# Attention and ternary FFN on eight cores: twelve instead of eight key tiles of the probabilities transposed by DMA, and loads released one by one

**Profile.** One profiled execution on the slowest core, in us unless ns is written; L12 is line 12 of the kernel. 1 busy time (PEld: TensorE's weight loads), 2 busy tenths in 40 slices (PEclk: granted clock), 3 DMA queues, 4 the chain that ended last, 5 costly groups with the idle time before them and its releaser, 6 DMA issues.

```text
span 2569.9 us, 37509 instructions; the slowest of 8 cores (2550.8 to 2569.9 us)
## 1 busy us (share of the span) xinstructions
PE 2487.4 (97%) x13344; PEld 1232.3 (48%) x13344; DVE 1258.8 (49%) x2081; ACT 1105.2 (43%) x1032; POOL 387.7 (15%) x484
## 2 busy tenths in 40 slices
PE   5987999999999999899999999999999999999999
PEld 3543455555555555455555444444444444444444
DVE  3454266665665655566666233766766760101011
ACT  4665233333333333457777202544554553323241
POOL 0000000000000000000000001455455450000000
PEclk9998999999999999999999999999999999999999
DMA  9732765647567657745555667446556559867581
GB/s 221 208 115 97 156 124 111 126 82 128 116 124 73 130 114 142 175 107 90 118 109 98 142 137 155 85 83 120 108 101 118 107 104 224 183 138 152 99 174 48
DMA packets 254293, 323.92 MB, mean 126 GB/s; under 512 B 146592, under 2 KB 188064, under 8 KB 250912
## 3 DMA queue, kind: packets, MB, share of 16 engines
q0 software_dynamic: 42752, 163.60, 35.5%
q1 hardware_dynamic: 72736, 99.18, 13.4%
q10 hardware_dynamic: 138624, 58.74, 12.4%
HBM read 358.68 MB, written 63.44 MB: 164 GB/s over the span
## 4 chain that ended last, share of the span: by engine, by line
PE 82%; DMA 6%; DVE 4%; ACT 3%; issue 3%; ACTq 1%; DVEq 0%; POOL 0%; POOLq 0%; SPq 0%
PE sc L557 13%; PE pa L398 11%; PE sc L624 11%; PE pa L394 8%; PE pa L557 5%; PE pa L624 4%; PE pav L473 4%; PE sc L421 4%; DMA AR<-AR 3%; PE pa L494 3%; PE sc L398 3%; PE sc L533 3%; PE pav L557 3%; PE pa L511 3%; PE pav L428 2%
## 5 line engine op out<-in xcount | busy, mean ns | idle before, releaser
L1066 ACT ACTIVATE AR<-AR 128x2048 f16<-128x2048 bf16 (+1 forms) x192 | 360.0, 1907 | 294.1 <-DMA AR<-wd 203.3
L398 PE MATMUL pa<-AR 128*128 128x512 bf16 x1536 | 357.2, 379 | 0.0
L557 PE MATMUL sc<-AR 128*128 128x512 f16 x1552 | 341.3, 379 | 0.0
L749 DVE CUSTOM_DVE_ANT_0 sc<-sc,MASK 128x1920 f32<-128x1920 f32 x128 | 277.0, 2164 | 110.9 <-PE sc L421 107.7
L1050 ACT COPY AR<-pav 128x1024 bf16<-128x1024 bf16 x95 | 96.1, 1012 | 497.7 <-PE pav L428 477.4
L624 PE MATMUL sc<-AR 128*128 128x512 bf16 x1280 | 286.5, 379 | 0.0
L1041 ACT ACTIVATE AR<-sc,smx 128x2176 bf16<-128x2176 f32 x128 | 265.9, 2077 | 21.1 <-DMA AR<-AR 14.8
L394 PE MATMUL pa<-AR 128*128 128x512 bf16 x1152 | 270.5, 381 | 0.0
L557 PEld LDWEIGHTS sc<-AR 128*128 128x128 f16 x1552 | 151.9, 98 | 183.1
L930 DVE TENSOR_TENSOR AR<-AR,SIL 128x512 f32<-128x512 f32 x32 | 22.0, 688 | 396.7 <-ACT SIL L1142 396.7
L398 PEld LDWEIGHTS pa<-AR 128*128 128x128 bf16 x1536 | 142.4, 98 | 149.4
(11 more groups left out here) (121 smaller groups left out, 2875.5 us busy)
## 6 DMA issues: line engine op xcount, KB each, us to landing
AR<-wg POOLq DMA_DIRECT2D x64, 512.0 KB, 6.3
AR<-wu POOLq DMA_DIRECT2D x64, 512.0 KB, 7.6
AR<-wd POOLq DMA_DIRECT2D x64, 512.0 KB, 7.3
AR<-x_tm ACTq DMA_DIRECT2D x16, 1024.0 KB, 6.7
d_v<-AR SPq DMA_DIRECT2D x24, 512.0 KB, 5.4
d_k<-AR SPq DMA_DIRECT2D x24, 512.0 KB, 8.8
AR<-d_k POOLq DMA_DIRECT2D x16, 768.0 KB, 10.0
AR<-d_v POOLq DMA_DIRECT2D x16, 768.0 KB, 7.5
```

The costliest lines, as they stand in the source:

```text
L398: mm = e.matmul(bank, AR[:, w0:w0 + 128], tokens(0, b if kind == "k" else 4 + b, k), start=(k == 0), stop=(k == DC - 1))
L557: mm = e.matmul(BANK[m % 8], f16(w0 + k * 128, 128), a[:, k], start=(k == 0), stop=(k == 7))
L749: chain(e.tensor_tensor_reduce(SC[:, 128:2048], SC[:, 128:2048], MASK[:, 128 * t + 128:128 * t + 2048], -SCALE, 3e38, ALU.add, ALU.min, sm ...
L1066: e.sign(out, AR[:, w0:w0 + 2048]).then_inc(s_sign, 1)
```

**Timings so far.**

- median of 3 runs: 2571.52 us (2571.21 to 2595.68)
- profiled execution, its own time: 2571.74 us
- its span (slowest core): 2569.9 us
- spans of the 8 cores: 2550.8 to 2569.9 us
- TensorE busy: 2487.4 us (97%)
- VectorE busy: 1258.8 us (49%)
- ScalarE busy: 1105.2 us (43%)
- transposes on TensorE (L428): x1344, of which 9 x 128 = 1152 for the probabilities
- DMA transposes (L1058): x128
- chain that ended last: PE 82%, DMA 6%, DVE 4%, ACT 3%

**Computes.**

```python
def reference(x, Wq, Wk, Wv, Wo, W_g, W_u, W_d):      # x: (2, 4096, 2048) f32
    xn = layernorm(x)
    q, k, v = (xn @ W).reshape(b, s, 16, 128) for W in (Wq, Wk, Wv)
    scores = einsum('bqhd,bkhd->bhqk', q, k)
    # masked where key > query, or query - key >= 2048
    attn = softmax(where(mask, -inf, scores) / sqrt(128))
    ctx = einsum('bhqk,bkhd->bqhd', attn, v).reshape(b, s, 2048)
    att = ctx @ Wo
    xq = activation_quant(rms_norm(xn))               # 8 bits, one scale per token
    p = silu(xq @ sign(W_g).T) * (xq @ sign(W_u).T)   # hidden size 8192
    return x + att * silu(p @ sign(W_d).T)
```

**Modification.** Twelve tiles instead of eight go by the DMA, and TensorE takes four and then one instead of eight and then one. Nothing else of attention is moved. The eight loads of quantized tokens, each issued with `s_pg` at 208 before, wait for 208 to 215 one by one. The first eight loads of FFN weights, released at 200 (four of them) and 212 (four), are released at 200, 203, 206, 209, 212, 214, 216 and 218, and the values of head 11 are loaded after the first of them instead of after the fourth.

```diff
-DT = 8
-PARTS = [(8, 16), (16, 17)]
+DT = 12
+PARTS = [(12, 16), (16, 17)]
...
                     if 208 <= u < 216:
                         i = u - 208
-                        e.wait_ge(s_pg, 208)
+                        e.wait_ge(s_pg, u)
                         e.dma_start(out=AR[:, xn_col(i):xn_col(i) + 2048], in_=d_xq[i]).then_inc(s_xqt, 16)
...
                 m = n - 8
                 if m < 0:
-                    e.wait_ge(s_pg, 200 if n < 4 else 212)
+                    e.wait_ge(s_pg, (200, 203, 206, 209, 212, 214, 216, 218)[n])
...
                 else:
-                    for n in range(4):
+                    load_weights(0)
+                    load_values(a + 3)
+                    for n in (1, 2, 3):
                         load_weights(n)
-                    load_values(a + 3)
                     load_keys(a + 4)
```

**Outcome.** Change in run time: +1.1%.

The changed kernel took 2602.61 us in the median of 6 runs (2594.09 to 2617.25), the kernel before 2573.74 us beside it. The ratio is 1.011, with a 95% interval of 1.0074 to 1.0146: 1.1% slower, where 1.5% faster was forecast.

What follows compares the result with a forecast made beforehand. TensorE was taken to set the time where the probabilities are made. From 2571.5 us, 28 us for transposes and 9 us for staggered loads were subtracted, giving 2534 us, range 2525 to 2552.

Steps and rivals of the forecast that it cites:

- the whole gain that was forecast: Whole kernel: 28 us from fewer TensorE transposes and 9 us from staggered loads, taking 2571.5 to 2534 us.
- TensorE bounds the stretch: Where the probabilities are made, 600 to 800 us: TensorE busy 197.9 of 200 us, so removed work shortens the kernel directly.
- Four transposes per row tile are worth 28 us: TensorE's queue: one transpose costs about 0.056 us; four of them, 0.22 us, 128 times, give 28 us.
- Staggered loads give back 9 us: Near 1058.62 us: spreading token and weight loads returns most of an 8.00 us TensorE wait and 2 us of slow matmuls.
- What is added is hidden: DMA transposes, half as much again each: landing in 7 to 8 us stays hidden before exponentials two tiles later.
- a tile period: Some 8.4 us per tile; the exponentials needing a DMA transpose come more than one such period later.
- one issue of 13.28 us: At 1058.62 us a DMA transpose's issue held ScalarE's queue, delaying the copy behind it; TensorE stood for 8.00 us.
- The clock: After the 8.00 us wait near 1058.62 us, ten matmuls took 4.47 us where eight take 1.89, about 2 us too much.
- The strongest way to the other side: Larger transposes late at nearly every tile, exponentials waiting 0.5 us, 128 times: 64 us, about 2598 us; slower by over 1%: 0.04.

**Why the prediction was wrong.**

The kernel was forecast at 2534 us, 1.5% faster, and took 1.011 times the time before. The main cause of the loss is that the larger DMA transposes are issued from ScalarE's queue, and that 10 to 14 of the 128 issues on each core are held there for 5 to 19 us, where 1 or 2 were before. With the issue moved to SyncE's queue and nothing else changed, the kernel went from 1.011 to 0.9946 of the time before, and the median span of a core from 2583.4 to 2536.9 us. The 46 us between them are more than the whole gain that was forecast (37 us).

Point by point:

- **TensorE bounds the stretch, and what leaves its queue there shortens the kernel.** True while its partners keep up. Between 600 and 800 us it was idle for 2.1 of 200 us before and for 9.7 after.
- **Four transposes per row tile are worth 28 us.** The 512 transposes did leave TensorE's queue. With the transposes issued from SyncE's queue, eight tiles took 2547.6 us and twelve 2536.9 us on a core; they ran on two chips, and with each against the kernel before on its own chip the difference is 7 us instead of 11. So 7 to 11 us came through. Of the rest 17 us are TensorE's waits (26.8 against 9.6 us), for exponentials that wait for the landing of the tile two before and for values that wait for theirs.
- **Staggered loads give back 9 us.** The cause was seen rightly: with the loads staggered and eight tiles, no issue was over 4.25 us on any core, where each core had one of 9.1 to 13.3 us. The size was off: TensorE's waits fell from 18.5 to 14.3 us, a core gained 5 us at most, and the ratio was 0.9999 (0.9964 to 1.0035). Together with twelve tiles the holds near that place were back, at 8.04, 8.51 and 17.20 us on the slowest core.
- **What is added is hidden, as the median landing of 7 to 8 us is less than a tile period, and rarer long ones cost a little.** This is the step that failed. The median landing was even shorter, 5.7 us, but neither it nor the median issue is what costs. The trace of before had one issue of 13.28 us, and it was read as one event of crowded loads that the staggering removes. The larger transposes made such holds common. Before, 10 of the 1024 issues of the eight cores were held over 5 us, each with 760 to 965 packets of the transpose ahead of it not yet started. With twelve tiles there were 101: 61 with such packets left (628 in the median), and 40 with none left, up to 8.1 us long. Both the size and the other loads have a part: of the issues with none left but other DMA queues keeping the engines at least 80% busy within 2 us of their start, 73 of 274 were held over 3 us with twelve tiles and 1 of 258 with eight; where the others kept them under 20% busy, 3 of 421 and 1 of 445.
- **A held issue is a wait of the engine that issues.** The forecast took the issue at its median, 1.25 us, and gave it no price. The copy out of the transpose bank stands behind it in ScalarE's program, and TensorE needs the copy before its next transpose: 45.6 us of TensorE's waits on the slowest core, 8.7 before.
- **The clock.** It stood in the forecast only as something to be gained. After TensorE had stood for 4.18 us behind one held issue, the granted clock was 0.50, the lower level, and seven matmuls took 3.19 us, where ten take 2.32 at full clock. From 600 to 1100 us the mean granted clock of the slowest core was 0.96, against 0.99 before; 0.03 of 500 us is up to 15 us of work.
- **The strongest way to the other side** was named as transposes that land or are issued late beside DMA engines already 63% busy, at 2598 us, with 0.5 us of the exponentials at every tile. The measured 2603 us are near that number by luck: TensorE waited mostly for the copies (45.6 us on the slowest core, 19.4 for the exponentials), and behind a dozen holds of 5 to 17 us instead of at every tile.

The sum by what was measured, for a core against the kernel with eight tiles and the same loads: 28 us less for the transposes, 56.4 - 14.3 = 42 us more of waits, up to 15 us for the clock, together up to 29 us more; measured 2583.4 - 2555.8 = 28 us more. It is a rough sum: the waits come from one execution of each kernel, and the clock from the slowest cores of the changed kernel and the kernel before.

The rivals: that the staggered loads brought the loss is out, as twelve tiles with the old loads took 1.0092 of the time. That late landing alone brought it is out too, as the landings stayed much as they were with the issue on SyncE's queue (median 5.1, longest 26.2 us on the slowest core) while 46 us went. That the move only freed ScalarE of the ordinary issues explains 8 to 12 us of the 46, what it brought with eight tiles. Why an issue is held is not settled. Room of a fixed number of packets in the queue doesn't explain it: held issues of the changed kernel returned with anything from 684 to 1604 packets under way, with eight tiles on SyncE's queue up to 1949 were under way after an issue, and 40 issues of twelve tiles were held over 5 us with none left before them. Room on the fullest of the 16 DMA engines remains possible; the packet records kept here don't tell the engines apart. Two transposes of six tiles in place of one of twelve cut TensorE's waits to 35.0 us without ending the long holds (up to 18.71 us).

**What to carry to other kernels.**

An issue of a DMA costs the issuing engine what its longest holds take, not its median: look at the maximum, count the issues above a few us, and see what stands behind them in that queue and who waits for that. Here large transposes did better on a queue that no one on the critical path stands behind; that alone was worth 0.7% with eight tiles (0.993, against 0.9999 with the same loads). And work taken off the bounding engine and given to DMA engines that are 63% busy comes back in part as waits: of 28 us, 7 to 11 were left on a core, and none that showed in the slowest of eight.

**What the runs showed of the hardware.**

- A transpose of twelve tiles lands 3.7 us after its issue with little beside it. One that was issued among a weight load, a store and two loads of a head landed after 21.56 us, and one of eight tiles at the same place after 15.5 us. The longest on the profiled core took 31.2 us.
- The Trainium skill expects 350 to 400 GB/s of a crossbar transpose, in "Advanced Engine Details and Errata", section "X-Bar Transpose (TRN2)". Here twelve tiles, 1536 packets of 256 B, took 2.1 us from the first packet to the last, in the median of the 378 that had the DMA engines nearly to themselves (other queues under 10%), and 1.5 us at the quickest. That is some 190 and 270 GB/s; for transposes of this size the measurement decides.
- The issue of a DMA transpose takes 1.21 to 1.29 us of its queue at the least, for six, eight, ten and twelve tiles, so the size shows in the holds and in the median (1.25 us with eight tiles, 1.58 with twelve on the slowest core).
